# Cross attention of a two-layer decoder: rounding on POOL, probabilities turned by DMA transposes, three score buffers

**Profile.** How to read it: one execution, slowest core, us unless ns; L and a number is a source line. 1 busy time by engine, 2 the same in 40 slices (tenths; PEclk the granted TensorE clock), 3 DMA queues, 4 the chain that set the end, 5 groups by cost and what they waited for, 6 DMA issues and landing times.

```text
span 1099.7 us, 19208 instructions
## 1 busy us (share of the span) xinstructions
PE 1024.9 (93%) x5878; PEld 664.3 (60%) x5879; DVE 718.7 (65%) x2279; ACT 579.5 (53%) x1273; POOL 152.5 (14%) x215
## 2 busy tenths in 40 slices
PE   5999989999969999999999769999999998899996
PEld 2677975666646666666666535555555556645665
DVE  0433346644467777777777889999999996542225
ACT  1211112222246666666666569999999998222220
POOL 4102010000442222222222200000000000120003
PEclk9955668999989999999999955555555555799999
DMA  9000000111500000000000550000000001011112
GB/s 356 26 1 1 1 1 1 38 38 54 245 0 2 1 0 0 0 0 0 0 0 0 230 230 1 2 0 0 0 0 0 0 0 58 1 48 43 39 47 87
DMA packets 14802, 42.58 MB, mean 39 GB/s; under 512 B 2608, under 2 KB 9776, under 8 KB 13616
## 3 DMA queue, kind: packets, MB, share of 16 engines
q1 hardware_dynamic: 13296, 37.89, 9.0%
q0 software_dynamic: 768, 2.10, 0.6%
q10 hardware_dynamic: 704, 2.16, 0.6%
HBM read 36.11 MB, written 6.03 MB: 38 GB/s over the span
## 4 chain that ended last, share of the span: by engine, by line
PE 76%; DVE 12%; issue 6%; ACT 2%; POOL 2%; DMA 2%; DVEq 0%; SPq 0%; ACTq 0%; POOLq 0%
PE psum L1196 20%; PE psum L806 9%; PE psum L411 7%; PE psum L815 7%; PE psum L1018 5%; PE psum L431 5%; PE psum L441 4%; PE psum L423 4%; PE psum L973 3%; PE psum L448 3%; DVE mx_t L913 3%; PE psum L1028 2%; PE psum L417 2%; DMA X<-in_x 1%; PE psum L825 1%
## 5 line engine op out<-in xcount | busy, mean ns | idle before, releaser
L913 DVE TENSOR_REDUCE mx_t<-psum 128x1 f32<-128x1024 f32 x128 | 156.6, 1223 | 14.4 <-DVE H L893 3.4
L815 PEld LDWEIGHTS psum<-ident_b,ctxT 128*128 128x128 bf16 x1024 | 98.4, 141 | 104.4 <-DVE ctxT L930 78.5
L861 ACT ACTIVATE probs_zone<-psum,nb_t,sq_all 128x1024 f32<-128x1024 f32 x128 | 153.6, 1200 | 12.0 <-DVE nb_t L927 12.0
L806 PE MATMUL psum<-kspT,early 64*128 64x512 bf16 x256 | 130.9, 617 | 12.8 <-ACT probs_zone L861 11.4
L815 PE MATMUL psum<-ident_b,ctxT 128*128 128x128 bf16 x1024 | 131.9, 310 | 0.0
L875 ACT ACTIVATE early<-psum 128x1024 bf16<-128x1024 bf16 x128 | 130.7, 1022 | 0.3 <-PE psum L815 0.2
L474 ACT ACTIVATE probs_zone<-probs_zone,region 128x128 f32<-128x128 f32 x256 | 99.6, 390 | 28.5 <-DVE region L530 28.5
L411 PE MATMUL psum<-region 128*128 128x384 f32 x256 | 101.1, 519 | 0.8 <-DVE region L498 0.8
L525 DVE CUSTOM_DVE_ANT_0 probs_zone<-psum,late 128x128 f32<-128x128 f32 x256 | 59.1, 287 | 58.8 <-issue 39.3
L1196 PE MATMUL psum<-early,region 128*128 128x256 f32 (+4 forms) x368 | 86.5, 393 | 1.7 <-ACT region L1501 0.9
L562 POOL TENSOR_TENSOR region<-region 128x320 f32<-128x320 f32 x64 | 55.1, 861 | 220.3 <-DVE region L507 220.3
(11 more groups left out here) (246 smaller groups left out, 1676.2 us busy)
## 6 DMA issues: line engine op xcount, KB each, us to landing
early<-in_fc SPq DMA_DIRECT2D x16, 256.0 KB, 2.8
region<-in_w_dn SPq DMA_DIRECT2D x1, 4096.0 KB, 32.4
region<-in_w_qkv SPq DMA_DIRECT2D x1, 3072.0 KB, 12.8
region<-in_WoT SPq DMA_DIRECT2D x1, 2048.0 KB, 20.4
early<-x_slots SPq DMA_DIRECT2D x16, 128.0 KB, 2.1
x_slots<-H SPq DMA_DIRECT2D x1, 1920.0 KB, 21.0
y_slots<-early SPq DMA_DIRECT2D x15, 128.0 KB, 1.7
region<-in_b_qkv SPq DMA_DIRECT2D x1, 1536.0 KB, 16.0
```

The costliest lines, as they stand in the source:

```text
L806: ins = pe.matmul(psum[:, k + n, :], qT_t[r, h // 2, :], kspT_j[r, h // 2, 4 * n:4 * n + 4, :], start=True, stop=True)
L815: ins = pe.transpose(psum[:, k, :].bitcast(BF16)[:, c * P:c * P + P], r_t[:, hh % 4, c * P:c * P + P], ident_b[:])
L861: act.activation(e_t[:, h % 2, :], psum[:, k:k + 2, :].rearrange("p k n -> p (k n)"), ACT.Exp, bias=nb_t[:, h % 2:h % 2 + 1], scale=scale_ ...
L913: dve.tensor_reduce(mx_t[:, h % 2:h % 2 + 1], psum[:, k:k + 2, :].rearrange("p k n -> p (k n)"), AX, ALU.max)\
```

**Timings so far.**

| what | value |
|---|---|
| timed runs | median 1103.12 us, 1102.5 to 1104.5 us (3 runs) |
| profiled execution | span 1099.7 us (no other time of it is given) |
| first score matmul of the stage | 640.8 us |
| last rounding of the stage starts | after 922.3 us |
| stretch 680 to 890 us, 210 us | PE busy 203.5, DVE 197.3, ACT 204.4, POOL 0 us |
| granted clock of TensorE there | 0.50 |
| DMA from 609 to 680 us | 178 GB/s; from 680 to 890 us at most 1 GB/s |

**Reference program.**

```python
def _L1_xattn_ref(x, cond, Wq, bq, Wkv, bkv, Wp, bp):
    ...
    def _fq_sym(x, axis):
        s = jnp.max(jnp.abs(x), axis=axis, keepdims=True) / 127.0
        s = jnp.maximum(s, 1e-08)
        q = jnp.clip(jnp.round(x / s), -127.0, 127.0) * s
        return x + jax.lax.stop_gradient(q - x)

    def _fq_unsigned(x, axis):
        s = jnp.max(x, axis=axis, keepdims=True) / 255.0
        s = jnp.maximum(s, 1e-08)
        q = jnp.clip(jnp.round(x / s), 0.0, 255.0) * s
        return x + jax.lax.stop_gradient(q - x)
    B, N, C = x.shape
    H, hd = (NUM_HEADS, HEAD_DIM)
    q = (x @ Wq + bq).reshape(1, B * N, H, hd)
    kv = (cond @ Wkv + bkv).reshape(1, -1, 2, H, hd)
    k, v = (kv[:, :, 0], kv[:, :, 1])
    scale = 1.0 / np.sqrt(hd).astype(np.float32)
    q = jnp.transpose(q * scale, (0, 2, 1, 3))
    k = jnp.transpose(k, (0, 2, 1, 3))
    v = jnp.transpose(v, (0, 2, 1, 3))
    q = _fq_sym(q, axis=-1)
    k = _fq_sym(k, axis=-1)
    v = _fq_sym(v, axis=2)
    attn = jnp.einsum('bhqd,bhkd->bhqk', q, k)
    attn = jax.nn.softmax(attn.astype(jnp.float32), axis=-1)
    attn = _fq_unsigned(attn, axis=-1)
    out = jnp.einsum('bhqk,bhkd->bhqd', attn, v)
    out = jnp.transpose(out, (0, 2, 1, 3)).reshape(B, N, C)
    return out @ Wp + bp
```

**Modification.** The rounding moves from DVE to POOL, in one operation per step. Each step's rounded probabilities are then turned by one DMA transpose from SBUF to SBUF, 128 x 1024 bf16, which SP issues, in place of eight transposes on PE and a copy on ACT. The two PSUM banks that held the turned blocks become a third pair for scores, and the exponentials get a third buffer, in the memory of `XT`. There are four buffers of rounded and four of turned probabilities. The weighted values are computed six steps behind the scores, in one of two banks by tile. The copies of the queries on DVE fall away, since PE reads `qspT` itself, and all 128 steps are written out, with no loop. The transposes stand on SP's queue behind the loads of `W_gu` and `W_dn`, and the loads of the shared expert's weights stand behind the transposes.

```diff
-        mx_t = sb("mx_t", [P, 2])
-        nb_t = sb("nb_t", [P, 2])
-        sums_t = sb("sums_t", [P, HX])
+        SBUFS = 3
+        mx_t = sb("mx_t", [P, SBUFS])
+        nb_t = sb("nb_t", [P, SBUFS])
+        sums_t = sb("sums_t", [P, 2, HX])
         rs_t = sb("rs_t", [P, HX])
         sv = sb("sv", [P, KD])
         rv = sb("rv", [P, KD])
-        e_t = probs_zone[:].rearrange("p (r n) -> p r n", r=2)
-        r_t = as_bf16(ctxT[:].rearrange("p k n -> p (k n)")).rearrange("p (r n) -> p r n", r=4)
-
-        rT_t = as_bf16(early[:, o:o + N]).rearrange("p (r n) -> p r n", r=2)
-        qT_t = as_bf16(early[:, o + N + 2 * D:o + 2 * N]).rearrange("p (j t) -> p j t", j=PAIRS)
+        e_t = [probs_zone[:, 0:N], probs_zone[:, N:2 * N], XT_flat[:, 0:N]]
+        RB = 4
+        r_t = as_bf16(ctxT[:].rearrange("p k n -> p (k n)")).rearrange("p (r n) -> p r n", r=RB)
+        rT_t = as_bf16(early[:, o:o + RB * N // 2]).rearrange("p (r c t) -> p r c t", r=RB, c=NB)
...
+        STEPS = NB * HX
+        LAG = 6
+        XO = 6
+        scores_ready, maxed, bias_ready = sem("scores_ready"), sem("maxed"), sem("bias_ready")
+        exp_done, rounded, weighted, tile_out = sem("exp_done"), sem("rounded"), sem("weighted"), sem("tile_out")
+        turned = [sem(f"probs_turned{r}") for r in range(RB)]
+
+        def scores_at(s):
+            k = 2 * (s % SBUFS)
+            return psum[:, k:k + 2, :].rearrange("p k n -> p (k n)")
 
         def cross_pe(pe):
+            pe.wait_ge(wp_ready, KD)
+
+            def scores(s):
+                b, h = s // HX, s % HX
+                if h == 0:
+                    pe.wait_ge(*read(("qspT", b)))
+                if s >= SBUFS:
+                    pe.wait_ge(exp_done, s - SBUFS + 1)
+                r = slice(h % 2 * SPL, h % 2 * SPL + SPL)
+                for n in range(G):
+                    ins = pe.matmul(scores_at(s)[:, n * 512:n * 512 + 512], qspT[r, h // 2, b * P:b * P + P],
+                                    kspT_j[r, h // 2, 4 * n:4 * n + 4, :], start=True, stop=True)
+                ins.then_inc(scores_ready, 1)
+
+            def weighted_values(s):
+                b, h = s // HX, s % HX
+                pe.wait_ge(turned[s % RB], 16 * (s // RB + 1))
+                if h == 0 and b >= 2:
+                    pe.wait_ge(tile_out, b - 1)
+                for c in range(NB):
+                    ins = pe.matmul(psum[:, XO + b % 2, h * DX:h * DX + DX], rT_t[:, s % RB, c, :],
+                                    v_int[:, c, h * DX:h * DX + DX], start=(c == 0), stop=(c == NB - 1))
+                ins.then_inc(weighted, 1)
...
+                pe.wait_ge(banks.free[k], banks.n[k])
+            for s in range(STEPS + LAG):
+                if s < STEPS:
+                    scores(s)
+                if s >= LAG:
+                    weighted_values(s - LAG)
...
+                    pe.wait_ge(tile_out, 2 * c + 2)
...
         def cross_act(act):
+            for s in range(STEPS):
+                b, h = s // HX, s % HX
+                act.wait_ge(bias_ready, s + 1)
+                if s >= SBUFS:
+                    act.wait_ge(rounded, s - SBUFS + 1)
+                if h == 0 and b >= 2:
+                    act.wait_ge(tile_out, b - 1)
+                act.activation(e_t[s % SBUFS], scores_at(s), ACT.Exp, bias=nb_t[:, s % SBUFS:s % SBUFS + 1],
+                               scale=sq_all[:, b, h:h + 1], accum_out=sums_t[:, b % 2, h:h + 1]).then_inc(exp_done, 1)
...
         def cross_dve(dve):
+            def output(b):
+                dve.wait_ge(weighted, HX * (b + 1))
+                dve.reciprocal(rs_t[:], sums_t[:, b % 2, :]).then_inc(qs_ready, 1)
+                dve.wait_ge(qs_ready, b + 1)
+                dve.tensor_tensor(H[:, b, :].rearrange("p (h c) -> p h c", c=DX),
+                                  psum[:, XO + b % 2, 0:D].rearrange("p (h c) -> p h c", c=DX),
+                                  rs_t[:].unsqueeze(2).to_broadcast([P, HX, DX]), ALU.mult).then_inc(tile_out, 1)
+                dve.wait_ge(tile_out, b + 1)
+
+            for s in range(STEPS):
+                b, h = s // HX, s % HX
+                k = s % SBUFS
+                dve.wait_ge(scores_ready, s + 1)
+                dve.tensor_reduce(mx_t[:, k:k + 1], scores_at(s), AX, ALU.max).then_inc(maxed, 1)
+                dve.wait_ge(maxed, s + 1)
+                dve.tensor_scalar(nb_t[:, k:k + 1], mx_t[:, k:k + 1], nsq_all[:, b, h:h + 1], LN255, ALU.mult, ALU.add)\
+                   .then_inc(bias_ready, 1)
+                if b and h == LAG + 2:
+                    output(b - 1)
+            output(NB - 1)
+
+        def cross_pool(pool):
+            for s in range(STEPS):
+                pool.wait_ge(exp_done, s + 1)
+                if s >= RB:
+                    pool.wait_ge(turned[s % RB], 16 * (s // RB))
+                pool.tensor_scalar(r_t[:, s % RB, :], e_t[s % SBUFS], MAGIC, MAGIC, ALU.add, ALU.subtract).then_inc(rounded, 1)
+
+        def cross_sp(sp):
+            for s in range(STEPS):
+                sp.wait_ge(rounded, s + 1)
+                if s >= RB:
+                    sp.wait_ge(weighted, s - RB + 1)
+                sp.dma_start_transpose(rT_t[:, s % RB], r_t[:, s % RB, :]).then_inc(turned[s % RB], 16)
...
             norm_layer(3, 3)
+            cross_pool(pool)
...
-            sp.wait_ge(banks.full[XS + 2], base2[XS + 2] + NB * HX // 2)
+            cross_sp(sp)
+            sp.wait_ge(scores_ready, STEPS)
```

More of the change, by code:

```diff
@@ L763, in queries_act @@
                                ACT.Copy).then_inc(free_of(("qspT", b)), 1)
[L765 to L790, removed]
@@ L792, in cross_pe @@
-        def cross_pe(pe):
-            for k in range(8):
[L794 to L834, removed]
@@ L839, in cross_pe @@
                     claim_(pe, ("a2T", c))
-                    pe.wait_ge(a_ready, 2 * (2 * c + 2))
+                    pe.wait_ge(tile_out, 2 * c + 2)
                     for k in range(KD):
@@ L869, in cross_act @@
                                ACT.Copy).then_inc(free_of(("a2T", c)), 1)
[L871 to L875, removed]
-        def cross_dve(dve):
[L878 to L907, removed]
-                    copy_queries(0, next_qspT[:, :, 0:P] if first_tile else next_qspT[:, :, bass.ds(trip * P, P)])
-                if fresh:
-                    k = XS + 2 * (h % 2)
-                    dve.wait_ge(banks.full[k], base2[k] + HX // 2 * trip + h // 2 + 1)
-                    dve.tensor_reduce(mx_t[:, h % 2:h % 2 + 1], psum[:, k:k + 2, :].rearrange("p k n -> p (k n)"), AX, ALU.max)\
-                       .then_inc(maxed2, 1)
-                if has(1):
-                    t, hh = before(trip, h, 1)
-                    if has(5) if fresh else True:
-                        t5, h5 = before(trip, h, 5)
-                        dve.wait_ge(banks.full[4 + h5 % 2], base2[4 + h5 % 2] + turn_use(t5, h5))
-                    k = XS + 2 * (hh % 2)
-                    dve.wait_ge(banks.free[k], base2[k] + HX // 2 * t + hh // 2 + 1)
-                    dve.tensor_scalar(r_t[:, hh % 4, 0:ROUND_FIRST], e_t[:, hh % 2, 0:ROUND_FIRST], MAGIC, MAGIC, ALU.add, ALU.subtract)
-                if fresh:
-                    dve.wait_ge(maxed2, s + 1)
-                    dve.tensor_scalar(nb_t[:, h % 2:h % 2 + 1], mx_t[:, h % 2:h % 2 + 1], scale_of(nsq_all, trip, h), LN255,
-                                      ALU.mult, ALU.add).then_inc(bias2, 1)
-                if has(1):
-                    dve.tensor_scalar(r_t[:, hh % 4, ROUND_FIRST:], e_t[:, hh % 2, ROUND_FIRST:], MAGIC, MAGIC, ALU.add, ALU.subtract)\
-                       .then_inc(rounded2, 1)
-                if h == OUT_STEPS[1]:
-                    output_half(trip, 0)
-                if h == OUT_STEPS[0] and not first_tile:
-                    output_half(trip - 1, 1)
-            tile_steps(dve, step, OUT_STEPS[0] + 1)
@@ L939, in build @@
-        maxed2 = sem("maxed2")
+        def cross_dve(dve):
+            def output(b):
[17 more added lines that the diff above has]
+            output(NB - 1)
```

**Estimate beforehand.** The prediction took DVE as the bound before and the transpose queue, 2.8 us a step, after: 128 x 2.8 + 20 = 378 us in place of 283, so 1103 + 95, about 1195 us, between 1028 and 1380.

**Effect.** The edit cost 16.1% of the run time.

The kernel became slower: 1280.7 us in place of 1103.54 us beside it, a ratio of 1.161 (95% interval 1.158 to 1.164), that is 177 us more. The profiled span went from 1099.7 to 1279.4 us.

A forecast was written before the change was run, and what follows sets the result against it.

The forecast's parts named there:

- Slower: Whole kernel: predicted to go from 1103 to about 1195 us, chance 0.60, against 0.38 for faster and 0.02 for the same.
- the transposes follow one another at about the pace of a plain load, 2.8 us: Layer 1 cross attention, DMA queue: each 256 KB transpose takes 2.8 us of queue time a step, which four buffers don't hide.
- 1.2 us likely and 1.8 us at most for POOL: Layer 1 cross attention: POOL's rounding of 1024 elements per step, upper estimate at 1.75 ns each, likely less with one operand.
- head and tail: Layer 1 cross attention before the change: some 8 us added to 128 x 2.15 = 275 us, 283 us in all.
- Ten more us for the weights still loading ahead of the first transposes: Start of the stage: first transposes stand behind weight loads on their queue, one taking 32.4 us; some 10 us more.
- DVE bounds the kernel before: Layer 1 cross attention before: DVE's maximum, two roundings and bias, 2.27 us together, set steps of about 2.15 us.
- The strongest way to the other side: Same stage: queue turns 256 KB in under 1.5 us, stage about 212 us, kernel 1032 us; chance of faster 0.38.

**Why the kernel became slower, and where the prediction was right and wrong.**

**The main cause: POOL's rounding sets the pace of every step.** The rounding of 128 x 1024 exponentials took 517 and 322 ns in two pieces on DVE; on POOL it takes 3667 ns in one, longer than everything else in a step. In the kernel after, POOL is busy 100 us of every 100 from 700 to 900 us and a step takes 3.6 us, against 2.21 us on the mean before. With the rounding put back on DVE and the rest of the change kept, the kernel took 1068.07 us, 3% faster than before (1100.51 us beside it); so moving the rounding costs 213 us, and all other parts of the change together give back some 32.

**Slower: right, but in part by luck.** The prediction was 1195 us within 1028 to 1380 (its terms add up to 1198); 1280.7 us was measured. It saw that both the move to POOL and the queue of transposes put a new station into the chain, and it took the wrong one for the bound: it gave the queue 2.8 us a step and POOL 1.2, and the runs showed some 1.5 us for the queue and 3.6 for POOL. That the forecast came out slower and within its range is luck so far as it rests on the queue, whose price was too high while POOL's was too low. With the measured price of the queue and its own price of POOL, the same sum would have made the kernel faster.

**The step that failed: the transposes follow one another at about the pace of a plain load, 2.8 us.** The time to landing was well guessed, 3.0 us measured. The step from there to the pace, that the next transpose waits until the one before it is through, was not: a transpose lands late, but the next ones are already on their way. With the rounding left out, so that only the exponential stood ahead of the transposes, a step took 1.49 us on the mean and the kernel 1005.85 us. And with the transposes left out and POOL's rounding kept it took 1278.28 us, 2.4 us less than the change and within the spread of its runs: the transposes cost nothing that shows beside POOL. Time to landing is not time per transfer.

**The term that was mis-sized: 1.2 us likely and 1.8 us at most for POOL.** It was taken from one large POOL operation of the kernel before, 2176 elements in 3818 ns, a product of two tensors (a second one, 2048 elements in 3615 ns, is of the same form), on the thought that one operand can't be dearer than two. It can: over the same 1024 elements, in one run, POOL took 1882 ns for the sum of two tensors, 2762 ns for a tensor plus one constant, and 3625 ns for a tensor with two constants, which is two arithmetic operations. The price hangs on the form of the instruction, not on the number of tensors that it reads; why the forms differ so is open. With 3.6 us a step for POOL in place of the queue's 2.8, and 8 us of head and tail without the extra for the weights, the prediction's sum gives 1103 - 283 + 128 x 3.6 + 8 = 1289 us, 8 us from what was measured.

The Trainium skill, "GPSIMD Engine Reference", section 4.1 "Engine selection", advises VectorE for elementwise work and says that GPSIMD is about twice as slow with two inputs and roughly at line rate with one. The advice agrees with this case. What it says of one input doesn't: with one input and two constants POOL took 3667 ns for what DVE did in 517 + 322 = 839 ns, 4.4 times, and even with one constant alone it took longer (2762 ns) than with two inputs (1882 ns). The measurement decides.

**Ten more us for the weights still loading ahead of the first transposes: not seen.** All 128 transposes landed 3.0 to 3.7 us after their issue. POOL's first rounding ended only at 650.96 us, and the load of `W_dn`, issued at 619.9 us and landing 32.6 us later, had 1.5 us left. With the rounding left out, transposes started at 641.4 us and the load landed at 648.0 us; there the first two took 7.5 and 6.9 us to landing, some 4 us over the median of 3.3. That this was the weights is likely but was not tried.

**DVE bounds the kernel before: not quite.** The busy shares were 94 to 97% on three engines. The four operations of DVE sum to 2.27 us by their rows, but their records overlap by about 0.1 us each, and when nothing else held it DVE did a step in 1.92 us. Most steps of the kernel before took 2.12 to 2.18 us, since PE and ACT had no gap either: PE had scores, transposes and values back to back, 2.13 us a turn, and ACT the exponential, its sum and the copy of the turned blocks, 2.16 us. By these rows either of them alone would have kept the step from 1.92 us, so the transposes and the copy both had to go; that is argued from the two timelines. What the third pair of score banks adds was not tried apart. With the outputs of the tiles the mean step was 2.21 us before and 1.96 us with the rounding back on DVE, and 128 x 0.25 = 32 us is the whole of that gain.

**The strongest way to the other side was right about the queue.** The prediction's main rival was that the transposes go at under 1.5 us a step, so that the kernel ends at 1032 us; they did go at 1.49 us with the rounding left out. What stopped it was POOL, which the rival had let pass at 1.5 us.

The Trainium skill, "DMA: Bandwidth & Descriptors", section "Latency and other measured facts", gives 261 GB/s for a DMA transpose, as measured on one kernel with a middle dimension that isn't contiguous; by estimate that made 1.0 us a step in the prediction. This case doesn't reach it: from SBUF to SBUF in pieces of 256 KB the profile shows 178 to 184 GB/s with the DMA engines full, and the measurement decides.

**What to carry to other kernels.**

Before an operation is moved to an idle engine, price it there in the same form, operand kinds included: a row of another form on that engine can be off by a factor of two, and the idle share says nothing of the price. For a queue of transfers keep two numbers apart, the time to landing, which buffers hide, and the time per transfer when several are under way, which they don't. When a change has several parts and one is a clear loss, put that one back alone: here the rest of it was 3% faster than the kernel before.

**What the runs showed of the hardware that was not expected.**

- POOL over 128 x 1024 f32: a tensor with two constants (two arithmetic operations) 3625 ns, with one constant 2762 ns, two tensors 1882 ns. Writing bf16 in place of f32 changed nothing for the two tensors (1882 ns both), and in other runs added 1% to the forms with constants (3667 and 2793 ns).
- POOL ran beside DMA transposes of 256 KB almost without harm: 3667 ns with them, 3653 ns without.
- A DMA transpose of 128 x 1024 bf16 from SBUF to SBUF kept SP's queue busy for 1.23 us and landed 3.0 us after its issue; with the rounding left out the 16 DMA engines were full at 178 to 184 GB/s, one transpose per 1.4 to 1.5 us.
- The exponential of 128 x 1024 from PSUM took 1204 ns whether it wrote f32 or bf16.
